# Embedding sums by gathers that add in SBUF, in a pooled embedding and projection kernel

**Trace summary.** The page is one execution under the profiler, slowest core; times in us unless marked ns, Lnnn a source line. Parts: engine busy times, 40 slices in busy tenths (PEclk is TensorE's granted clock), DMA queues, the critical chain, the costliest instruction groups (busy, mean ns, idle before and its releaser), DMA issues.

```text
span 376.9 us, 4630 instructions
## 1 busy us (share of the span) xinstructions
PE 325.4 (86%) x1504; PEld 268.5 (71%) x1504; DVE 228.4 (61%) x403; ACT 196.2 (52%) x248; POOL 148.7 (39%) x144
## 2 busy tenths in 40 slices
PE   0898819999878199949979986999999999999996
PEld 0777718888556188838868865878888888888885
DVE  8998673708999896139985518970037775453000
ACT  1645700235666134258734237854378887887431
POOL 4777777762655637705677772200000000000000
PEclk9999978999999789998999996999999999999999
DMA  8999646999999849996699999475999999984222
GB/s 282 383 387 384 218 123 190 338 388 393 394 388 319 262 115 328 393 393 210 179 366 334 396 388 365 129 224 165 352 395 393 393 362 363 347 283 161 90 99 92
DMA packets 58149, 110.81 MB, mean 294 GB/s; under 512 B 8030, under 2 KB 51728, under 8 KB 58124
## 3 DMA queue, kind: packets, MB, share of 16 engines
q1 hardware_dynamic: 39292, 73.22, 52.9%
q0 software_dynamic: 11200, 23.71, 19.1%
q10 hardware_dynamic: 7632, 13.57, 11.3%
HBM read 97.88 MB, written 25.60 MB: 328 GB/s over the span
## 4 chain that ended last, share of the span: by engine, by line
PE 44%; DVE 20%; DMA 19%; SPq 6%; issue 5%; ACT 3%; DVEq 1%; ACTq 0%
PE out_ps L336 14%; PE out_ps L338 14%; DMA logits_dram<-late 14%; PE out_ps L343 14%; DVE w_lo L503 10%; DVE acc L563 8%; SPq L212 6%; DMA w_raw<-weight_dram 5%; ACT w_hi L366 2%; PE user_ps L310 1%; ACT late L379 1%; PE user_ps L318 1%; DVE keys L466 1%; DVEq L204 1%; DVE mean L569 1%
## 5 line engine op out<-in xcount | busy, mean ns | idle before, releaser
L247 POOL DMA_INDIRECT rows<-table_dram,pick x140 | 148.4, 1060 | 89.6 <-DVE acc L563 47.6
L503 DVE TENSOR_TENSOR w_lo<-w_raw,w_hi 128x500 fp32r<-128x500 f32 x184 | 124.5, 678 | 85.3 <-ACT w_hi L366 79.9
L336 PE MATMUL out_ps<-w_hi,user_hi 128*128 128x500 f32 x400 | 158.4, 396 | 10.1 <-DVE w_lo L503 9.6
L338 PE MATMUL out_ps<-w_lo,user_hi 128*128 128x500 f32 x400 | 157.3, 393 | 0.0
L379 ACT ACTIVATE late<-out_ps 128x500 f32<-128x500 f32 x100 | 58.3, 583 | 117.6 <-PE out_ps L343 68.4
L343 PE MATMUL out_ps<-w_hi,user_lo 128*128 128x500 f32 x400 | 106.9, 389 | 0.0
L336 PEld LDWEIGHTS out_ps<-w_hi,user_hi 128*128 128x128 f32 x400 | 76.7, 192 | 26.6 <-DVE w_lo L503 10.5
L366 ACT ACTIVATE w_hi<-w_raw 128x2000 fp32r<-128x2000 f32 x46 | 85.9, 1867 | 16.7 <-DMA w_raw<-weight_dram 12.1
L338 PEld LDWEIGHTS out_ps<-w_lo,user_hi 128*128 128x128 f32 x400 | 76.7, 192 | 15.2
L343 PEld LDWEIGHTS out_ps<-w_hi,user_lo 128*128 128x128 f32 x400 | 75.8, 190 | 15.4
L563 DVE SCALAR_TENSOR_TENSOR acc<-rows,weight,acc 128x512 f32<-128x512 f32 x99 | 69.4, 750 | 15.3 <-DMA rows<-table_dram,pick 15.1
(11 more groups left out here) (44 smaller groups left out, 48.6 us busy)
## 6 DMA issues: line engine op xcount, KB each, us to landing
w_raw<-weight_dram SPq DMA_DIRECT2D x46, 1000.0 KB, 13.0
logits_dram<-late SPq DMA_DIRECT2D x100, 250.0 KB, 6.5
late<-bias_dram ACTq DMA_DIRECT2D x53, 250.0 KB, 6.0
rows<-table_dram,pick POOLq DMA_INDIRECT x140, 6.1
late<-ids_dram SPq DMA_DIRECT2D x1, 300.0 KB, 3.1
late<-ids_dram SPq DMA_DIRECT2D x1, 100.0 KB, 2.1
late<-bias_dram SPq DMA_DIRECT2D x2, 48.8 KB
```

Source lines behind the costliest of these rows:

```text
L247: pool.indirect_dma_start(rows[:, n % ROW_RING, :], None, table_dram, bass.IndirectOffsetOnAxis(pick[:, q, k:k + 1].bitcast(U32), 0), boun ...
L336: pe.matmul(out_ps[b], user_hi[:, q, k, :], w_hi[:, j, k, :], start=False, stop=False, skip_group_check=n in seeds)
L338: pe.matmul(out_ps[b], user_hi[:, q, k, :], w_lo[:, j, k, :], start=False, stop=False, skip_group_check=n in seeds)
L503: ins = dve.tensor_tensor(w_lo[:, j, k, :], w_raw[:, j, k, :], w_hi[:, j, k, :].bitcast(F32), ALU.subtract)
```

**Timings so far.**

| what | value |
|---|---|
| median of 3 runs | 380.33 us (378.87 to 380.7) |
| profiled execution | 378.66 us, span 376.9 us |
| TensorE busy | 325.4 us (86%) |
| VectorE busy | 228.4 us (61%) |
| ScalarE busy | 196.2 us (52%) |
| GpSimd busy | 148.7 us (39%) |
| DMA, mean over the span | 294 GB/s, 110.81 MB |
| gathers' queue (q0) | 11200 packets, 23.71 MB, 19.1% of 16 engines |

**Task.**

```python
valid = sequence_ids < emb_table.shape[0]
safe_ids = jnp.where(valid, sequence_ids, 0)
seq_emb = emb_table[safe_ids] * valid[..., None]
denom = jnp.maximum(valid.sum(axis=1, keepdims=True), 1.0)
logits = (seq_emb.sum(axis=1) / denom) @ proj_w + proj_b
```

**Modification.** The ring of row buffers is replaced by two sets of six sums (128x512 float32 each) in SBUF, tiles taking the sets in turn. A gather now adds its rows onto a sum by DMA (`compute_op=add`); gather k of a tile goes onto sum k mod 6 and waits until gather k-6 has landed on it. Numbers beyond the table are always skipped, and no row has a weight. The sums are cleared first, on ScalarE for tiles 0 and 1 and on VectorE for tiles 2 and 3. For tile 0 TensorE adds the six sums through one diagonal matrix that holds 1/count; for a later tile VectorE adds six sums in six instructions, scaled by 1/count. VectorE's program is now ordered by projections instead of by row additions; the mean of a tile is closed one projection before it is turned, and the sets of tiles 2 and 3 are cleared after the sums of tiles 0 and 1 have been read. The low part of a chunk comes six projections after the last one of the chunk it replaces. The test for more rows than 32 or 36 (a loop that is empty for these inputs) moves with it; on VectorE tile 0's now stands ahead of the low parts and the sort of tile 2.

```diff
-ROW_RING = 12
+SUMS = 6
+SETS = 2
-LOW_LAG = 14
+LOW_LAG = 6
-        rows = sb("rows", [P, ROW_RING, hidden], F32)
+        sums = sb("sums", [P, SETS, SUMS, hidden], F32)
-        acc = [ps(f"acc{a}", [P, hidden]) for a in range(2)]
+        total = ps("total", [P, hidden])
+        def landings(q, a):
+            return sum(len(range(a, rows_of(p), SUMS)) for p in range(q % SETS, q + 1, SETS))
...
-            def gather(n, q, k):
-                if n >= ROW_RING:
-                    before = n - ROW_RING
-                    if before < FIRST_ROWS:
-                        pool.wait_ge(rows_summed, before + 1)
-                    else:
-                        pool.wait_ge(rows_added, before - FIRST_ROWS + 1)
+            def gather(q, k):
+                z, a = q % SETS, k % SUMS
+                if k < SUMS:
+                    pool.wait_ge(sums_cleared[z], SUMS * (q // SETS) + k + 1)
+                else:
+                    pool.wait_ge(row_landed[z][a], 16 * (landings(q - SETS, a) + k // SUMS))
                 pool.indirect_dma_start(
-                    rows[:, n % ROW_RING, :], None, table_dram,
+                    sums[:, z, a, :], None, table_dram,
                     bass.IndirectOffsetOnAxis(pick[:, q, k:k + 1].bitcast(U32), 0),
-                    bounds_check=items - 1, oob_is_err=False).then_inc(row_landed[n % ROW_RING], 16)
+                    bounds_check=items - 1, oob_is_err=False, compute_op=ALU.add).then_inc(row_landed[z][a], 16)
...
-            for n in range(FIRST_ROWS):
-                if n == FIRST_ROWS - ROW_RING + SLOTS:
-                    add_extra()
...
-                for k in range(depth):
-                    mm = pe.matmul(user_ps[:, k, :], rows[:, n % ROW_RING, k * P:(k + 1) * P],
-                                   diagonals[:, n % DIAGONALS, :], start=(n == 0 and k == 0),
-                                   stop=(n == FIRST_ROWS - 1 and k == depth - 1))
-                mm.then_inc(rows_summed, 1)
+            pe.wait_ge(tile_gathered, 1)
+            for i in range(SUMS):
+                a = (FIRST_ROWS + i) % SUMS
+                pe.wait_ge(row_landed[0][a], 16 * landings(0, a))
                 for k in range(depth):
+                    mm = pe.matmul(user_ps[:, k, :], sums[:, 0, a, k * P:(k + 1) * P], share_diagonal[:, :],
+                                   start=(i == 0 and k == 0), stop=(i == SUMS - 1 and k == depth - 1))
+            mm.then_inc(first_summed, 1)
...
+            for a in range(SUMS):
+                clear_first(0, a)
             act.wait_ge(bias_landed, 32)
...
+            for a in range(SUMS):
+                clear_first(1, a)
...
+            dve.wait_ge(loops_ready, 1)
+            pick_extra(0)
             for v in range(RING):
                 low(v)
             sort_later(2)
-
-            dve.wait_ge(loops_ready, 1)
-            dve.wait_ge(mean_cleared, 1)
-            add_extra(0)
-            dve.sem_inc(mean_made, 1)
             user_low(0)
-            for m in range((TILES - 1) * LATER_ROWS):
+            clear_sums(SETS)
+            sort_later(3)
+            for n in range(len(work)):
+                for q in range(1, TILES):
+                    if n == turn[q] - 1:
+                        close_mean(q)
+                        if q + SETS < TILES:
+                            clear_sums(q + SETS)
+                    if n == turn[q] + 1:
+                        user_low(q)
                 for v in range(RING, len(loads)):
-                    if 2 * last[v - RING] + LOW_LAG == m:
+                    if last[v - RING] + LOW_LAG == n:
                         low(v)
-                add_row(m)
-                q = 1 + m // LATER_ROWS
-                if m % LATER_ROWS == LATER_ROWS - 1:
-                    close_mean(q)
...
```

More of the change, by code:

```diff
@@ L30 @@
 SPREADS = 5
-DIAGONALS = 16
 ALONE = 20
@@ L99, in build_program @@
         pick = sb("pick", [P, TILES, 5 * SLOTS], I32)
-        weight = sb("weight", [P, TILES, 5 * SLOTS], F32)
         taken = sb("taken", [P, SLOTS], F32)
@@ L103, in build_program @@
         extra_pick = sb("extra_pick", [P, SLOTS], I32)
-        extra_weight = sb("extra_weight", [P, SLOTS], F32)
         count = sb("count", [P, TILES], F32)
@@ L113, in build_program @@
         ident = sb("ident", [P, P], F32)
+        share_diagonal = sb("share_diagonal", [P, P], F32)
+        zero = sb("zero", [P, 1], F32)
         bias_pick = sb("bias_pick", [P, CHUNKS], F32R)
         bias_parts = sb("bias_parts", [P, chunk], F32R)
-        rows = sb("rows", [P, ROW_RING, hidden], F32)
+        sums = sb("sums", [P, SETS, SUMS, hidden], F32)
         mean = sb("mean", [P, hidden], F32)
@@ L141, in build_program @@
         bias_raw = early(chunk)
-        diagonals = early(DIAGONALS * P).rearrange("p (k m) -> p k m", m=P)
         ramp = early(P)
@@ L163, in build_program @@
         picks_ready = sem("picks_ready")
[L164 to L167, removed]
+        zero_made = sem("zero_made")
+        share_diagonal_made = sem("share_diagonal_made")
+        sums_cleared = [sem(f"sums_cleared{z}") for z in range(SETS)]
+        row_landed = [[sem(f"row_landed{z}_{a}") for a in range(SUMS)] for z in range(SETS)]
         gathers_started = sem("gathers_started")
-        rows_summed = sem("rows_summed")
-        rows_added = sem("rows_added")
+        tile_gathered = sem("tile_gathered")
+        first_summed = sem("first_summed")
+        total_steps = sem("total_steps")
         extra_picked = [sem(f"extra_picked{q}") for q in range(TILES)]
@@ L174, in build_program @@
         extra_added = [sem(f"extra_added{q}") for q in range(TILES)]
-        mean_cleared = sem("mean_cleared")
-        mean_started = sem("mean_started")
         mean_made = sem("mean_made")
@@ L239, in _, with gather_extra @@
         def _(pool):
-            def gather(n, q, k):
-                if n >= ROW_RING:
-                    before = n - ROW_RING
-                    if before < FIRST_ROWS:
-                        pool.wait_ge(rows_summed, before + 1)
-                    else:
-                        pool.wait_ge(rows_added, before - FIRST_ROWS + 1)
+            def gather(q, k):
[4 more added lines that the diff above has]
+                    pool.wait_ge(row_landed[z][a], 16 * (landings(q - SETS, a) + k // SUMS))
                 pool.indirect_dma_start(
-                    rows[:, n % ROW_RING, :], None, table_dram,
+                    sums[:, z, a, :], None, table_dram,
                     bass.IndirectOffsetOnAxis(pick[:, q, k:k + 1].bitcast(U32), 0),
-                    bounds_check=items - 1, oob_is_err=False).then_inc(row_landed[n % ROW_RING], 16)
-            def gather_extra(n, q):
+                    bounds_check=items - 1, oob_is_err=False, compute_op=ALU.add).then_inc(row_landed[z][a], 16)
+            def gather_extra(q):
                 n_loops = load_loops(pool, q)
                 with pool.If(n_loops > 0):
+                    for a in range(SUMS):
+                        pool.wait_ge(row_landed[q % SETS][a], 16 * landings(q, a))
                     with pool.Fori(0, n_loops) as d:
@@ L258, in gather_extra @@
                         pool.sem_inc(gathers_started, 1)
[L259 to L262, removed]
                         for k in range(SLOTS):
+                            if k >= SUMS:
+                                pool.wait_ge(extra_landed[q][k - SUMS], d * 16 + 16)
+                                pool.sem_inc(gathers_started, 1)
                             pool.indirect_dma_start(
-                                rows[:, (n + k) % ROW_RING, :], None, table_dram,
+                                sums[:, q % SETS, k % SUMS, :], None, table_dram,
                                 bass.IndirectOffsetOnAxis(extra_pick[:, k:k + 1].bitcast(U32), 0),
[L267 to L271, removed]
+                                bounds_check=items - 1, oob_is_err=False, compute_op=ALU.add
+                                ).then_inc(extra_landed[q][k], 16)
+                        for k in range(SLOTS):
+                            pool.wait_ge(extra_landed[q][k], d * 16 + 16)
+                        pool.sem_inc(extra_added[q], 1)
             for q in range(TILES):
@@ L277, in _ @@
                         pool.wait_ge(picks_ready, 3 + q)
-                    gather(n, q, k)
-                    n += 1
+                    gather(q, k)
                 if q == 0:
                     pool.wait_ge(loops_ready, 1)
-                gather_extra(n, q)
+                gather_extra(q)
+                pool.sem_inc(tile_gathered, 1)
         @block.tensor
@@ L292, in _ @@
             mm.then_inc(counts_turned, 1)
-            def add_extra():
-                pe.wait_ge(mean_made, 1)
-                for k in range(depth):
-                    mm = pe.matmul(user_ps[:, k, :], mean[:, k * P:(k + 1) * P], ident[:, :], start=False, stop=False)
-                mm.then_inc(mean_turned, 1)
```

(128 more changed lines are left out.)

**Forecast.** The prediction took TensorE to bound the last stage and wait mostly for VectorE in the three before. Of 43 us to gain, late loads and sums keep 16: 380 - 27 = 353 us, 336 to 376 in 8 cases of 10.

**Effect.** Change in run time: +10.3%.

The changed kernel takes 418.95 us (median of 4 runs, 418.44 to 420.05) against 380.51 us before on the same chip: a ratio of 1.1025, 95% interval 1.0995 to 1.1056. It is 38 us slower.

A forecast was written before the change was run, and what follows sets the result against it.

The forecast's parts named there:

- the 16 us kept for late loads and sums: Before the third turn: late chunk loads and late sums were let keep about 16 of the 43 us to be gained.
- About 40 us are lost, mostly to VectorE: From tile 0's sum to the third turn: TensorE waits, as VectorE puts low parts between row additions and hands means last.
- The start: Tile 0's mean, no longer waiting behind the sort of tile 2, was given a gain of 3 to 4 us.
- If every loss went: Whole kernel with no loss left in the early stages: the time would be near 337 us.
- the 43 us: Whole kernel: the possible gain, from 380 us to near 337 us if every loss went.
- one to two times a plain gather: DMA engines: an adding gather must also read its target, estimated to cost between one and two times a plain one.
- The pace: Six sums, one gather at a time each: one gather per 1.2 us at 6.1 us landing, per 1.7 at 9.
- The way to the other side: Adding gathers land in about 12 us, third turn slips from 254 to about 300, time about 425 us; slower: chance 0.14.

**Why the prediction was wrong.**

The prediction gave 353 us and faster; the time is 418.95 us. The main cause of the measured outcome is the price of a gather that adds. With the adding alone taken away, and six sums, clearing, closing and every order left as changed, the kernel took 379.68 us against 380.88 before, a ratio of 0.9994.

So two steps failed. That VectorE alone held the early stages is wrong by the 27 us from the forecast 353 to the 380 us with plain gathers: the DMA engines held the same stages. That an adding gather costs GpSimd what a plain one does, and that its cost on the DMA engines fits into the 16 us kept for late loads and sums, is wrong by the 39 us from there to 418.95.

The price of adding has two parts.

- On GpSimd an adding gather is busy 1.55 us where a plain one needs 1.00 us, whatever its size: the same 1553 ns with a quarter of the row. In the changed kernel one gather comes per 1.98 us, and the last of the 140 starts at 279.9 us, while in the kernel before the last mean was already turned at 254 us. Two runs show this part nearly by itself: adding quarter rows, which take the DMA engines 0.38 us per gather, less than plain whole rows with 0.51, at 1.93 us per gather, took 404.98 us (one run); plain whole rows, slowed on GpSimd to 1.91 us per gather, 405.25 us. That is 25 of the 39 us. A pace of 1.53 us cost nothing (376.24 us, one run): up to there the stages hide it.
- On the DMA engines an adding gather takes 0.98 us of all sixteen for its whole rows, a plain one 0.51. While the adding gathers run, full DMA engines move 283 GB/s on average (75 to 282 us) instead of 387 (70 to 120 us in the kernel before), chunk loads and stores come late, and the first turn slips to 165.6 us, against 139.1 with adding quarter rows at nearly the same pace. The remaining 14 us (418.95 against 404.98) go with this part. A part of it acts through GpSimd: whole adding rows land so late that GpSimd waited 10.8 us for them, with quarter rows 3.7, and its last gather started 7 us later. In the changed kernel's own trace the DMA part is the one that binds from 75 to 280 us: VectorE waits for no gather before the second and third closings, and late stores make up 129 us of the chain between 77 and 278 us.

What the DMA part would cost at a plain gather's pace was not tried, so the two shares are the step from 380 to 405 and the step from 405 to 419, not two costs that add up in any order. An estimate from the busy shares says that it would not be small: up to the third turn the DMA engines were busy for 0.88 of 253.6 us before and for 0.98 of 294.4 us after, 223 and 289 us. At the shares of 1.05 to 1.09 that full windows show, 289 us of work need 265 to 275 us, so the DMA part alone would also have put the third turn behind the 254 us of before.

The Trainium skill, "DMA: Bandwidth & Descriptors", section "SWDGE vs HWDGE vs iDMA", says that the descriptors of DMAs issued from GpSimd are computed in software on GpSimd. The trace agrees in that GpSimd itself is busy for each gather, for a time that does not depend on the bytes, 1553 ns for 128 columns and 1554 ns for 512. Why adding takes it 0.55 us more, no run shows.

The prediction's steps, one by one:

- "About 40 us are lost, mostly to VectorE", between tile 0's sum and the third turn. The loss was read rightly, but put down to one engine where two held the same stages. In the kernel before, VectorE is 97% busy from 90 to 130 us and the DMA engines are full from 70 to 120 us, at 387 GB/s (window and length, busy us of TensorE, its weight loads, VectorE, ScalarE and GpSimd, granted clock, DMA share, GB/s):

```profile
90.00:130.00 40.00, 27.79 (x114) 20.42 (x113) 38.85 (x59) 23.40 (x22) 22.77 (x20) 0.97 1.00 355
70.00:120.00 50.00, 44.59 (x190) 34.70 (x188) 36.80 (x57) 25.61 (x24) 28.73 (x27) 1.00 1.04 387
```

  The page before had a sign of it, the shares of the chain that ended last, in which VectorE and the DMA engines stand almost level:

```profile
PE 44%; DVE 20%; DMA 19%; SPq 6%; issue 5%; ACT 3%; DVEq 1%; ACTq 0%
```

  The runs that tell: row additions off VectorE with plain gathers, 379.68 us; the kernel before with a quarter of the gather bytes and VectorE's work unchanged, 365.67 us; both, 347.05 us. This step failed first: even at the price of plain gathers the kernel was not faster.
- The start would come 3 to 4 us earlier, since tile 0 no longer waits behind a sort. With plain gathers it did, by 8.4 us (53.7 against 62.1 us). With adding gathers it came 8 us later (70.1 us), since 32 issues at GpSimd's slower pace take until 61 us.
- If every loss went, about 337 us. No run contradicts this bound: the changed kernel with plain gathers of a quarter row came to 347.05 us.
- Of the 43 us, late loads and late sums would keep 16. With plain gathers they kept nearly all of it (379.68 us), and the adding took 39 us more.
- Adding was put at one to two times a plain gather on the DMA engines. It was 1.9 times (0.98 against 0.51 us), at the upper end of the range. The sum had no figure of its own for it, and the 16 us kept for late loads and sums were not worked out from it: 0.47 us more for each of 140 gathers are 65 us of work for all sixteen engines.
- The pace was put at 1.2 to 1.7 us by the landing, with an issue of 1.06 us as before. The issue of an adding gather was taken to cost what a plain one costs; it was 1.55 us and 0.3 us between two, and the landing, which rose from 6.1 to 9.0 us, held GpSimd for only 10.8 us in all. The pace was 1.98 us. The 0.3 us were left out for plain gathers too, which came one per 1.38 us and not per 1.06. The issue is the mis-sized term that is enough to turn the sign: at its pace, with nothing added, the kernel took 405.25 us.
- The way to the other side was a third turn near 300 us and a time near 425. That is close to what came (294.4 and 418.95), but not by its landing of 12 us, so the closeness is luck: the landing was 9.0 us, and the gathers filled GpSimd, and the DMA engines, back to back.

**What to carry to other kernels.**

Before taking work off an engine that looks like the limit, look at what else is full in the same windows; here two limits stood at nearly the same height: taking the row additions off VectorE alone brought 1 us, cutting the gathers' bytes alone 15, both 34. Letting the DMA add instead of VectorE was no free move here: it charged the issuing engine (1.55 us instead of 1.00) and the DMA engines (0.98 instead of 0.51), so multiply both prices by the number of gathers and compare the sum with the time at which the last of them is needed. A cost that is taken from a plain transfer should be measured once with the new operation, over a few issues, before a schedule is built on it.

**What the runs showed of the hardware.**

- An adding gather of 128 item numbers, of which 83 on average moved a row (23.71 MB over 140 gathers and 2048 bytes), kept GpSimd busy for 1554 ns (median), a plain one for 999 ns, and it made no difference whether 512 or 128 columns were moved (1553 and 997 ns for 128).
- With whole rows a plain gather left 80 packets and an adding one 144 for the same bytes; with quarter rows it was 32 (4480 / 140) and 144. A gather's time on all sixteen DMA engines was 0.51 and 0.98 us with whole rows, 0.17 (6.9% of 345.0 us, over 140) and 0.38 with quarter rows. The Trainium skill, "DMA: Bandwidth & Descriptors", section "The descriptor swizzle", counts nine write descriptors on each of sixteen engines for one 1 MiB transfer to 128 partitions, which makes 144: the adding gathers' packets have that number, the plain ones' do not. What a packet of either kind holds, no run shows.
- With the DMA engines full, chunk loads and adding gathers together ran at 265 GB/s (share 1.09, 10 to 50 us), chunk loads and plain gathers at 385 (share 1.04, 10 to 40 us in the kernel before). The gathers' bytes were counted the same, 23.71 MB, so the loss shows only in the share of their queue, 32.8% against 19.1%.
